# Entry of an experts' stage: normalisation by batch in the stage before, gate rows from TensorE, first silu earlier

**Profile.** The page is one execution under the profiler, slowest core; times in us unless marked ns, Lnnn a source line. Parts: engine busy times, 40 slices in busy tenths (PEclk is TensorE's granted clock), DMA queues, the critical chain, the costliest instruction groups (busy, mean ns, idle before and its releaser), DMA issues. The chain is left out here.

```text
span 875.9 us, 14839 instructions
## 1 busy us (share of the span) xinstructions
PE 739.8 (84%) x5248; PEld 596.7 (68%) x5248; DVE 528.5 (60%) x1045; ACT 430.6 (49%) x870; POOL 358.5 (41%) x208
## 2 busy tenths in 40 slices
PE   5899996654998597468898899977889999999997
PEld 5677774543797482156676676755678888888886
DVE  5755564666678585378888789927434444443443
ACT  3444552873444366776667566514533334333331
POOL 2610031111234302179999898831033443344332
PEclk9989998666999699779999999999689999999999
DMA  9200000000000003110302102001063443433421
GB/s 346 76 1 1 1 2 1 1 1 1 0 1 1 1 0 74 45 30 2 90 8 56 42 1 50 1 1 37 25 175 96 114 124 87 125 110 99 126 66 48
DMA packets 21394, 45.28 MB, mean 52 GB/s; under 512 B 2459, under 2 KB 11931, under 8 KB 20700
## 3 DMA queue, kind: packets, MB, share of 16 engines
q1 hardware_dynamic: 21340, 44.56, 17.5%
HBM read 43.31 MB, written 1.25 MB: 51 GB/s over the span
## 5 line engine op out<-in xcount | busy, mean ns | idle before, releaser
L1643 DVE TENSOR_TENSOR_SCAN m_h<-m_decay,m_u 128x256 f32<-128x256 f32 x256 | 151.2, 663 | 25.0 <-PE m_u L1692 24.1
L1963 POOL TENSOR_TENSOR e_act<-e_gated,e_share_rows 128x512 f32<-128x512 f32 x56 | 91.1, 1627 | 163.2 <-DVE e_gated L2128 138.0
L1540 ACT ACTIVATE m_decay<-m_deltaT,m_A 128x256 f32<-128x256 f32 x256 | 109.3, 497 | 60.7 <-DVE m_h L1643 58.8
L1609 POOL TENSOR_TENSOR m_h<-m_h,m_C 128x2048 f32<-128x2048 f32 x24 | 109.5, 4572 | 16.9 <-DVE m_h L1643 16.8
L2128 DVE TENSOR_TENSOR e_gated<-e_silu,e_up 128x512 f32<-128x512 f32 x56 | 38.4, 687 | 104.8 <-ACT e_silu L2065 82.3
L1692 PE MATMUL m_u<-m_b_diag,m_dxT 128*128 128x256 f32 x512 | 74.0, 295 | 11.0 <-DVE m_h L1643 11.0
L2065 ACT ACTIVATE e_silu<-e_gate 128x512 f32<-128x512 f32 x56 | 33.4, 598 | 99.0 <-PE e_gate L251 99.0
L1692 PEld LDWEIGHTS m_u<-m_b_diag,m_dxT 128*128 128x128 f32 x512 | 65.5, 194 | 22.6 <-DVE m_h L1643 18.1
L1707 PE MATMUL m_y_parts<-m_h,identity 64*64 64x256 f32 x1024 | 65.1, 394 | 2.9 <-POOL m_h L1609 2.9
L251 PE MATMUL e_out<-e_weights_high,e_act_high 128*128 128x256 f32 x224 | 63.6, 284 | 2.9 <-DVE e_act_low L2118 2.8
L251 PE MATMUL e_out<-e_weights_high,e_act_low 128*128 128x256 f32 x224 | 63.8, 285 | 0.0
(11 more groups left out here) (341 smaller groups left out, 1925.1 us busy)
## 6 DMA issues: line engine op xcount, KB each, us to landing
e_weights<-in_experts SPq DMA_DIRECT2D x28, 384.0 KB, 4.2
m_C<-c_scratch SPq DMA_DIRECT2D x6, 1024.0 KB, 9.2
e_share_rows<-share_scratch SPq DMA_DIRECT2D x24, 256.0 KB, 4.0
e_share_rows<-share_scratch SPq DMA_DIRECT2D x16, 384.0 KB, 3.8
m_wide<-c_scratch SPq DMA_DIRECT2D x2, 1024.0 KB, 8.2
e_share_rows<-share_scratch SPq DMA_DIRECT2D x16, 128.0 KB, 3.2
X<-in_x SPq DMA_DIRECT2D x4, 256.0 KB, 5.2
fsT<-in_fsT SPq DMA_DIRECT2D x1, 1024.0 KB, 7.7
```

The source lines that it names most:

```text
L1540: a = eng.activation(dec[:, k % ND, n, :], keep.delta[:, e, b * S:(b + 1) * S], ACT.Exp, scale=keep.A[:, s:s + 1])
L1609: eng.tensor_tensor(hb[:, at_h, :, :], hb[:, at_h, :, :], keep.C[m % 3], ALU.mult).then_inc(p_r, 1)
L1643: h = eng.tensor_tensor_scan(hb[:, k % NB, n, :], dec[:, k % ND, n, :], inputs[:, n, :], 0.0, ALU.mult, ALU.add)
L1963: eng.tensor_tensor(AC[:, h, :], GU[:, h, :], CB[:, r, h * HALF:(h + 1) * HALF], ALU.mult).then_inc(ac_r.sem, 1)
```

**Old kernel.**

| | before |
|---|---|
| median of 3 runs (lowest to highest) | 875.94 us (874.14 to 878.31) |
| profiled execution | 877.7 us, span 875.9 us |
| busy: PE, DVE, ACT, POOL | 739.8, 528.5, 430.6, 358.5 us |
| mean granted TensorE clock | 0.926 |
| last statistics of context attention end | 609.37 us |
| router's product on TensorE | 617.04 to 624.08 us |
| first down product of the experts begins | 642.85 us |

**Reference program.**

```python
def _layernorm(x, axis=-1, eps=1e-05):
    m = jnp.mean(x, axis=axis, keepdims=True)
    v = jnp.var(x, axis=axis, keepdims=True)
    return (x - m) / jnp.sqrt(v + eps)
...
def _L1_ffn_ref(...):
    x = hidden_states.reshape(-1, h)
    logits = x @ router_weight.T
    probs = jax.nn.softmax(logits.astype(jnp.float32), axis=-1)
    topv, topi = jax.lax.top_k(probs, TOP_K)
    topv = topv / jnp.sum(topv, axis=-1, keepdims=True)
    combine = jnp.zeros((T, E), probs.dtype).at[jnp.arange(T)[:, None], topi].add(topv)
    g = jnp.einsum('th,ehf->etf', x, w_gate)
    u = jnp.einsum('th,ehf->etf', x, w_up)
    act = jax.nn.silu(g) * u
    out = jnp.einsum('te,etf,efh->th', combine, act, w_down)
    shared = jax.nn.silu(x @ sw_gate) * (x @ sw_up) @ sw_down
    out = out + jax.nn.sigmoid(x @ sgate_w) * shared
...
    x = x + _L1_xattn_ref(_layernorm(x, axis=-1), ...)   # context attention
    x = x + _L1_ffn_ref(_layernorm(x, axis=-1), ...)     # experts
```

**Change tried.** In context attention each batch is aggregated as soon as its statistics are there, GpSimd forms the reciprocal roots, and the first three batches are scaled. In the experts' block each batch has a bank of its own to be turned in, the first weights are rounded ahead of the normalised rows, high and low parts are made batch by batch, and the router's product waits for one batch at a time. The gate's sigmoid is formed as 1/(1+exp(-x)), and TensorE spreads it over the partitions by eight products with the identity; the shared expert's units read these rows (`SHB`) in place of those that came through DRAM. The first silu and its gating stand ahead of the copies of the turned shares.

```diff
 # context attention, GpSimd
             nm.sems.clear_stale(eng)
+            for b in range(B):
+                nm.rstd_of(eng, 5, b)
 # context attention, VectorE
                 nm.statistics(eng, 5, b)
+                nm.aggregate(eng, 5, b)
+                if b:
+                    nm.scaled(eng, 5, b - 1)
 # experts, SyncE
             def loads(i, slots, first, last):
                 for r in range(slots):
-                    if not first:
-                        wl_r.before(eng, i, r)
-                        weights_of(i, r)
-                    for a, (p, n, e) in enumerate(owners(None if first or last else i, r)):
-                        if not first:
-                            ac_r.before(eng, i, 2 * r + 1)
+                    if first:
+                        continue
+                    wl_r.before(eng, i, r)
+                    weights_of(i, r)
+                    if last:
+                        continue
+                    for a, (p, n, e) in enumerate(owners(i, r)):
+                        ac_r.before(eng, i, 2 * r + 1)
                         eng.dma_start(CB[p:p + n, r, :], ...)
 # experts, GpSimd
-            nm.gpsimd(eng, 5)
...
+                        if first and r == 0:
+                            eng.wait_ge(shb_r, h + 1)
+                        rows = SHB[:, h * HALF:(h + 1) * HALF] if shared else CB[:, r, h * HALF:(h + 1) * HALF]
-                        eng.tensor_tensor(AC[:, h, :], GU[:, h, :], CB[:, r, h * HALF:(h + 1) * HALF], ALU.mult).then_inc(ac_r.sem, 1)
+                        eng.tensor_tensor(AC[:, h, :], GU[:, h, :], rows, ALU.mult).then_inc(ac_r.sem, 1)
 # experts, TensorE
-            nm.tensor(eng, 5, GP)
-            eng.wait_ge(nm.xnT_ready, 6 * B)
+            for b in range(B):
+                nm.turn(eng, 5, b, first_banks[b])
             eng.wait_ge(w["router"][1], 16)
             for t in range(NT):
+                if t % TT == 0:
+                    eng.wait_ge(nm.xnT_ready, 5 * B + t // TT + 1)
                 for k in range(KD):
                     mm = eng.matmul(OUT[0][:, t * 64:t * 64 + NR], ...)
             mm.then_inc(lg_r, 1)
-            eng.wait_ge(x.low_ready, 2)
+            def shared_rows():
+                eng.wait_ge(sg_r, 1)
+                for t in range(NT):
+                    mm = eng.matmul(OUT[2 + t // 4][:, (t % 4) * P:(t % 4 + 1) * P], SH[:, t, NX:NR].to_broadcast((P, P)),
+                                    nm.ident[:, :], start=True, stop=True)
+                    if t % 4 == 3:
+                        mm.then_inc(shb_ps, 1)
             def turn_shares():
-                eng.wait_ge(sh_r, 2)
+                eng.wait_ge(shb_r, 2)
+                eng.wait_ge(sh_r, 1)
...
+                    if first and u < 2:
+                        eng.wait_ge(x.low_ready, 2 * u + 2)
...
+                    if first and u == 0:
+                        shared_rows()
                     if first and u == 1:
                         turn_shares()
 # experts, ScalarE
-            nm.scalar(eng, 5, GP, after=x.scalar)
             high_weights(0, 0, True)
+            for b in range(B):
+                at = slice(b * S, (b + 1) * S)
+                eng.wait_ge(nm.turned, 5 * B + b + 1)
+                eng.activation(nm.xnT[:, :, at], first_banks[b][:, :].rearrange("p (k t) -> p k t", k=KD),
+                               ACT.Copy).then_inc(nm.xnT_ready, 1)
+                eng.wait_ge(nm.xnT_ready, 5 * B + b + 1)
+                eng.activation(x.high[:, :, at], nm.xnT[:, :, at], ACT.Copy).then_inc(x.high_ready, 1)
+            lg = OUT[0][:, :].rearrange("p (t c) -> p t c", c=64)
+            eng.wait_ge(lg_r, 1)
             eng.wait_ge(nmx_r, 1)
+            eng.activation(en[:, :], lg[:, :, NX], ACT.Exp, scale=-1.0).then_inc(en_r, 1)
...
-            eng.activation(SH[:, :, NX], lg[:, :, NX], ACT.Sigmoid).then_inc(sh_r, 1)
-            for n in range(2):
-                eng.wait_ge(sht_ps, 1)
-                eng.activation(SHT[:, n * HALF:(n + 1) * HALF], OUT[2 + n][0:NR, :], ACT.Copy).then_inc(sht_r, 1)
+            nm.load_table(eng, ACT.Silu)
+            def early():
+                for n in range(2):
+                    eng.wait_ge(shb_ps, n + 1)
+                    eng.activation(SHB[:, n * HALF:(n + 1) * HALF], OUT[2 + n][:, :], ACT.Copy).then_inc(shb_r, 1)
+            def shares_out():
+                for n in range(2):
+                    eng.wait_ge(sht_ps, 1)
+                    eng.activation(SHT[:, n * HALF:(n + 1) * HALF], OUT[2 + n][0:NR, :], ACT.Copy).then_inc(sht_r, 1)
...
-                    if u % 2 == 0 and not last:
+                    if u % 2 == 0 and not last and not (first and u == 0):
                         high_weights(i, u // 2 + 1, first)
                     ...
                     eng.activation(SG[:, u % 2, :], GP[u % 2][:, :], ACT.Silu).then_inc(si.sem, 1)
+                    if first and u == 0:
+                        early()
+                    if first and u == 1:
+                        shares_out()
+                        high_weights(i, 1, first)
 # experts, VectorE
-            nm.vector(eng, 5)
-            x.vector(eng)
+            nm.scaled(eng, 5, B - 1)
             low_weights(0, 0, True)
+            for b in range(B):
+                x.low_of(eng, b)
             eng.wait_ge(lg_r, 1)
             eng.tensor_reduce(nmax[:, :], lg[:, :, 0:NX], AX.X, ALU.max, negate=True).then_inc(nmx_r, 1)
+            eng.wait_ge(en_r, 1)
+            eng.tensor_scalar(ed[:, :], en[:, :], 1.0, None, ALU.add).then_inc(ed_r, 1)
+            eng.wait_ge(ed_r, 1)
+            eng.reciprocal(SH[:, :, NX], ed[:, :]).then_inc(sg_r, 1)
             ...
                 eng.match_replace(REST[:, t, :], tops[:, t, :], EV[:, t, :], 0.0).then_inc(rest_r, 1)
+            gate(0, 0, True)
             eng.wait_ge(rest_r, NT)
...
-                    if u % 2 == 0 and not last:
+                    if u % 2 == 0 and not last and not (first and u == 0):
                         low_weights(i, u // 2 + 1, first)
-                    si.now(eng, i, u) ... GU = SG * UP
+                    if not (first and u == 0):
+                        gate(i, u, first)
+                    if first and u == 1:
+                        low_weights(i, 1, first)
```

More of the change, by code:

```diff
@@ L1881, in experts @@
         CB = sb("e_share_rows", [P, RING, T])
+        SHB, en, ed = sb("e_shared_rows", [P, T]), sb("e_shared_exp", [P, NT]), sb("e_shared_sum", [P, NT])
         SG = sb("e_silu", [P, 2, HALF])
@@ L1886, in experts @@
         OUT = [ps(f"e_out{n}") for n in range(4)]
+        first_banks = (GP[0], UP[0], GP[1], UP[1])
         sem = lambda n: nm.sems.new(n)
@@ L1890, in experts @@
             sem(f"e_{n}") for n in ("sh0", "tot", "rtot", "sh", "shtp", "sht", "shtout", "done", "stored"))
+        en_r, ed_r, sg_r, shb_ps, shb_r = (sem(f"e_{n}") for n in ("shared_exp", "shared_sum", "shared_r", "shared_ps", "shared_rows"))
         w_in = [sem(f"e_w_in{n}") for n in range(RING)]
@@ L1911, in owners @@
         def owners(i, r):
-            if i is None:
-                return [(a * P // 2, P // 2, NX) for a in range(2)]
             cut, e = FX - r * (P - FX), (RING + 1) * (i - 1) + r
@@ L1956, in share @@
                 for r in range(slots):
-                    eng.wait_ge(c_in[r][0], 16 * i + 16)
-                    eng.wait_ge(c_in[r][1], 16 * i + 16)
+                    shared = first or last
+                    if not shared:
+                        eng.wait_ge(c_in[r][0], 16 * i)
+                        eng.wait_ge(c_in[r][1], 16 * i)
                     for h in range(2):
                         u = 2 * r + h
+                        if first and r == 0:
+                            eng.wait_ge(shb_r, h + 1)
+                        rows = SHB[:, h * HALF:(h + 1) * HALF] if shared else CB[:, r, h * HALF:(h + 1) * HALF]
                         gu_r.now(eng, i, u)
                         (al_r.now(eng, i, u - 2) if u >= 2 else al_r.before(eng, i, 4 + u))
-                        eng.tensor_tensor(AC[:, h, :], GU[:, h, :], CB[:, r, h * HALF:(h + 1) * HALF], ALU.mult).then_inc(ac_r.sem, 1)
+                        eng.tensor_tensor(AC[:, h, :], GU[:, h, :], rows, ALU.mult).then_inc(ac_r.sem, 1)
             passes(eng, share)
@@ L2039, in high_weights @@
                 eng.activation(WH[:, r % RING, :], W[:, r % RING, :], ACT.Copy).then_inc(wh_r.sem, 1)
-            nm.scalar(eng, 5, GP, after=x.scalar)
             high_weights(0, 0, True)
+            for b in range(B):
[7 more added lines that the diff above has]
+            eng.wait_ge(lg_r, 1)
             eng.wait_ge(nmx_r, 1)
+            eng.activation(en[:, :], lg[:, :, NX], ACT.Exp, scale=-1.0).then_inc(en_r, 1)
             eng.wait_ge(cut_r, 1)
-            lg = OUT[0][:, :].rearrange("p (t c) -> p t c", c=64)
             for t in range(NT):
```

(16 more changed lines are left out.)

**After the run.** Change in run time: -0.47%.

| | before | after |
|---|---|---|
| median of 9 runs (lowest to highest) | 877.42 us (873.42 to 878.43) | 871.72 us (871.24 to 873.19) |
| ratio to before, 95% interval | | 0.9953 [0.9934, 0.9972] |
| profiled execution, its span | 877.7 us, 875.9 us | 871.24 us, 869.1 us |
| mean granted TensorE clock | 0.926 | 0.933 |

By the ratio the change takes 0.47% off, 4.1 us of 877.42, with an interval from 2.5 to 5.8; the two medians lie 5.70 us apart, as the runs before spread over 5 us. The profiled execution after is the fastest of its nine. The two spans differ by 6.8 us, but 2.05 of these lie ahead of the change: context attention's first addition to X begins at 602.72 us before and at 600.67 after.

A forecast was written before the change was run, and what follows sets the result against it. TensorE was taken to bound the experts' stage from the third unit on, with serial waits ahead, where alone the change acts. 0.3 + 2.0 + 1.7 and a little from the third unit's clock gave 4.3 us: 871.6 us, range 869.3 to 874.2.

The forecast's parts named there:

- the entry: Start of the experts' block: aggregates and three of four normalisations move into context attention; claimed to give nothing, perhaps 0.2 us.
- The 2.01 us wait before the first down product goes: Before 642.85 us: with the DRAM round trip gone, the act's low part is ready near 637; 2.0 us in the sum.
- One slow stretch stays in the third unit and the later one goes, 1.7 us: Third unit and after: shorter idle stretches leave one slow clock episode and remove the later, which cost about 1.7 us.
- The rows' products cost 1.7 us of TensorE: Between the first two units: eight products for the shared gate's rows add some 1.7 us of TensorE, an estimate.
- The block begins 2.8 us later, the first weights land 2.9 us after their issue, and the router begins as before: Experts' start: weights issued near 612.4 instead of 609.64, landed at 615.3; router's product begins near 616.8, before at 617.04.
- So the entry gives nothing, perhaps 0.2 us: Experts' start: router's product begins about as before and lasts 7.04 us, so the gain is nothing, perhaps 0.2 us.
- The third unit gains nothing, 0.3 us: Third unit's start: copies and the second weights' parts still stand ahead, so 636.0 against 636.26; 0.3 in the sum.

**Why the prediction was right in its total and wrong at the entry.**

The forecast was 871.6 us with a range of 869.3 to 874.2, a gain of 4.3 us; 871.72 us was measured, 0.9953 [0.9934, 0.9972] of before. That the two times agree within 0.1 us is luck: the forecast counted from 875.94 us, the median of three runs, where nine runs gave 877.42, and by the ratio the gain is 4.1 us, anything from 2.5 to 5.8. Counted in the two profiles from context attention's first addition to X ("the anchor" below) to the second down product of the experts, the change is worth 46.11 - 41.31 = 4.80 us.

**The main cause is that the shared gate's rows no longer pass through DRAM before the first down product.** With the rows put back through DRAM and all the rest of the change kept, the kernel took 876.7 us, 0.9999 [0.9974, 1.0025] of before, so the other parts without these rows show no gain; with the rows from TensorE (and the gate's new form that they need) as the only part, it took 871.78 us, 0.9973 [0.9948, 0.9997]. Through DRAM, the first down product comes 11.1 to 11.3 us after the shares are turned, in three kernels that differ otherwise; with TensorE's rows 5.9 to 8.1 us, in four. The trip itself is a write of 1.93 us and a read of 4.20 us in the chain before, with a copy ahead and an issue between. The Trainium skill, page "DMA: Bandwidth & Descriptors", section "Anatomy of one DMA — SWDGE (gpsimd) path", gives about 2.0 us of fixed cost, for setup and completion, to a transfer that GpSimd issues. The two here were issued by SyncE, and the smaller, the write of 132 KB, took 1.93 us.

Point by point:

- *The 2.01 us wait before the first down product goes.* Right: after the change no wait stands there. With the rows back in DRAM and the rest of the change kept it was 3.78 us.
- *One slow stretch stays in the third unit and the later one goes, 1.7 us.* Right in kind: the stretch from the turned shares to the first down product had 0.81 of full clock, the 17.2 us behind it 0.98 in place of 0.90. From the first to the second down product it took 637.54 to 641.98 = 4.44 us in place of 642.85 to 648.83 = 5.98, so 1.54 us were given back.
- *The rows' products cost 1.7 us of TensorE.* 1.78 us here, and 2.04 in two kernels without the new entry, where the clock was low for part of them.
- *The block begins 2.8 us later, the first weights land 2.9 us after their issue, and the router begins as before.* 9.35 us after the anchor in place of 6.92, so 2.43 later; 3.16 us to landing; the router's product began 0.3 us sooner, 14.01 us after the anchor in place of 14.32. Right.
- *"So the entry gives nothing, perhaps 0.2 us": this step failed.* It took over the router's 7.04 us unchanged. They were 7.04 us at a granted clock of 0.50; after the change the product took 5.26 us, as its first 2.3 us ran at 1.00 and the 2.9 behind them at 0.59, and the first gate product began 2.09 us sooner (19.27 against 21.36). Of that 0.97 us went back: gate and up product of the first unit took 2.72 + 2.23 = 4.95 us against 2.61 + 1.37 = 3.98, because the clock rose at nearly the same moment after the anchor. So in the profile the entry is worth 1.12 us net where the forecast had at most 0.2. In time this is not shown: with the entry as the only change the kernel ran at 0.9991 [0.9964, 1.0019], which cannot be told from nothing.
- *The third unit gains nothing, 0.3 us.* It gained 1.01 us. The forecast added 1.7 us of products ahead of this unit and still put it 0.3 us sooner, so it took the wait there to become about 2.0 us shorter. From the turned shares to the third unit 2.87 us passed in place of 4.60, 1.73 less, against 1.78 of products. What it lacked is again the entry, by whose net gain the shares were turned only 0.72 us later than before. The wait is shorter since the weights' low part now ends it; before, it was the gating of the first two units, behind two silus and a table load of 1.28 us. With the silu put back behind the copies, and its table still loaded early, the third unit began 0.6 us later than with the whole change. The Trainium skill, page "ScalarE: Activation LUTs", section "What ACT_TABLE_LOAD costs", has 1283 ns for the load; the trace agrees, with 1.28 us.

So in the profile the sum was -2.09 + 0.97 + 1.78, then -1.73 up to the third unit, -2.25 up to the first down product and -1.54 up to the second: 4.86 us off, which is the 4.80 but for gaps of a few hundredths. Term by term the profiles give 1.01 at the third unit, 2.25 behind it and 1.54 of clock, where the forecast had 0.3, 2.0 and 1.7: the entry's net gain, which it left out, is most of the difference of 0.5 us, and that is small against the interval of the ratio. So the total could not show the miss.

What stays open: how much each of the two smaller parts is worth in time. With the change but for its entry the kernel ran at 0.9960 [0.9934, 0.9986], with the first silu back behind the copies at 0.9959 [0.9933, 0.9985], and both intervals hold 0.9953. And with the rows from TensorE as the only part the first down product stood at 40.11 us after the anchor in the profile, as late as before (40.13), with the clock's rise at least 2.9 us later; there the profile's gain, 1.52 us at the second down product, came behind it. Whether that is the usual case for this kernel was not tried, since each kernel has one profile.

**What to carry to other kernels.**

When a row must be spread over the partitions for the next step, look at whether a matrix product with the identity can do it: here 1.8 us of TensorE replaced a chain that set the next product at 11 us after its input; with that chain left in place, what the other parts saved ahead of it ended in a wait of 3.78 us, and the time was that of before. Before crediting work ahead of a product at low clock, ask when the clock will rise: 1.0 of the 2.1 us won there was returned. And anchor two traces at the last instruction that both share before the change, which lay 2.05 us apart here.

**What the runs showed of the hardware.**

- **The clock rises at different moments under the same instructions.** The kernel before, the change but for its entry, and the rows from TensorE as the only part have the same TensorE work up to the first up product, and their first gate product begins 21.36 us after the anchor in all three; the up product took 1.37, 2.56 and 2.56 us. Busy time by stretch (PEclk is third from the end), first before, where the anchor is 602.72, then with the rows as the only part, where it is 599.91:

```profile
626.20:626.40 0.20, 0.20 (x2) 0.20 (x1) 0.14 (x1) 0.20 (x1) 0.00 (x0) 0.50 0.00 0
626.40:626.60 0.20, 0.20 (x2) 0.16 (x2) 0.15 (x2) 0.20 (x1) 0.00 (x0) 0.96 0.00 0
...
614.20:621.27 7.07, 7.04 (x33) 7.04 (x34) 2.35 (x3) 1.79 (x2) 0.00 (x0) 0.50 0.01 2
621.27:623.80 2.53, 2.53 (x7) 1.95 (x8) 2.08 (x12) 1.95 (x10) 0.00 (x0) 0.50 0.01 3
623.80:626.50 2.70, 2.70 (x8) 2.12 (x7) 2.53 (x21) 1.14 (x2) 0.00 (x0) 0.50 0.00 0
626.50:627.50 1.00, 1.00 (x9) 1.00 (x8) 0.39 (x1) 0.00 (x0) 0.00 (x0) 0.77 0.00 0
```

  With the rows alone the clock stays at its lower level, 1.2 GHz, through 12 us in which TensorE is hardly ever idle, and rises 26.6 us or more after the anchor; before, it rose near 626.4, 23.7 us after it. The Trainium skill, page "TensorE: Matmul & The Clock Gate", section "What's actually happening", calls the ramp run-variable and lets the point of the rise vary by 500 ns either way. The runs agree that it varies; here the rises lie at least 2.9 us apart.
- **The router's product, 32 instructions with 33 columns each, took 7.04 us in three kernels with the entry as before and 5.26 to 5.41 us in four with the new entry.** The longer ones ran at 0.50 of full clock throughout (617.00 to 624.10 us in the kernel before). The shorter ones began just after the clock had come back up, and it fell again during them; with the whole change:

```profile
612.00:614.68 2.68, 2.02 (x11) 1.65 (x9) 0.60 (x1) 1.44 (x3) 0.00 (x0) 0.60 0.94 353
614.68:617.00 2.32, 2.25 (x17) 2.02 (x18) 1.68 (x3) 2.26 (x5) 0.00 (x0) 1.00 0.06 19
617.00:619.94 2.94, 2.94 (x17) 2.94 (x18) 1.46 (x3) 1.60 (x3) 0.00 (x0) 0.59 0.00 0
```

- **A VectorE product of shares took 1.33 us beside a GpSimd product in place of 0.42.** After the change it ran from 626.74 us, while GpSimd ran its first product of the act (626.49 to 627.78); with the first silu back behind the copies, GpSimd stood idle and the same VectorE instruction took 0.42 us, as it did before. This is one case; in it the longer product lay off the path.
